# Geometric mask ahead of the output projection, another order at the boundary, and 24 constant products on TensorE: a decoder layer on one core

**Profile.** How to read it: one execution, slowest core, us unless ns; L and a number is a source line. 1 busy time by engine, 2 the same in 40 slices (tenths; PEclk the granted TensorE clock), 3 DMA queues, 4 the chain that set the end, 5 groups by cost and what they waited for, 6 DMA issues and landing times.

```text
span 432.3 us, 7667 instructions
## 1 busy us (share of the span) xinstructions
PE 356.0 (82%) x2321; PEld 253.1 (59%) x2338; DVE 341.3 (79%) x936; ACT 267.4 (62%) x532; POOL 139.0 (32%) x160
## 2 busy tenths in 40 slices
PE   1849898899988989889879553987998998999794
PEld 1725565555655556555656332666777777777573
DVE  4595989988998898988984738788888989888542
ACT  1254677776768767687685544476847567584542
POOL 1202234434454344332541222432333323332210
PEclk9988999999989999899998968698999999999899
DMA  8970021000000000000000000000000000000001
GB/s 219 271 248 2 2 74 51 0 14 15 12 14 0 14 13 14 14 2 14 12 14 14 0 1 1 2 0 0 14 13 14 13 26 2 25 12 14 12 26 37
DMA packets 13711, 13.43 MB, mean 31 GB/s; under 512 B 2007, under 2 KB 12887, under 8 KB 13543
## 3 DMA queue, kind: packets, MB, share of 16 engines
q1 hardware_dynamic: 13671, 12.94, 10.2%
HBM read 10.84 MB, written 2.10 MB: 30 GB/s over the span
## 4 chain that ended last, share of the span: by engine, by line
PE 40%; DVE 32%; issue 16%; ACT 7%; DMA 1%; POOL 1%; SPq 1%; DVEq 1%; ACTq 0%; POOLq 0%
PE wide L706 9%; PE bank L935 7%; PE wide L691 4%; PE wide L827 4%; DVE a_g_diag L1260 3%; DVE c_z L1039 3%; ACT c_q2T L472 2%; DVE c_hh L1048 2%; DVE a_att L1266 2%; PE wide L715 2%; DVE c_am L1061 2%; PE wide L796 2%; PE wide L819 2%; DVE a_rot_s L1212 2%; PE bank L721 1%
## 5 line engine op out<-in xcount | busy, mean ns | idle before, releaser
L407 POOL TENSOR_TENSOR c_h_lo<-c_hb,c_h_hi 128x512 fp32r<-128x512 f32 x32 | 41.0, 1280 | 78.7 <-ACT c_h_hi L461 73.4
L706 PE MATMUL wide<-had,c_h_hi 128*128 128x512 f32 x128 | 55.6, 434 | 7.3 <-ACT c_q2T L472 7.3
L706 PE MATMUL wide<-had,c_h_lo 128*128 128x512 f32 x128 | 52.7, 412 | 0.0
L691 PE MATMUL wide<-c_q_T,w_tern_all 128*128 128x256 bf16 x256 | 38.1, 293 | 10.2 <-DVE c_hh L1048 9.2
L935 PE MATMUL bank<-w_o,a_att 128*128 128x256 f32 x128 | 35.1, 421 | 11.6 <-DVE a_att L1266 10.6
L454 ACT ACTIVATE c_sl<-c_z 128x512 f32<-128x512 f32 x32 | 20.1, 629 | 33.3 <-DVE c_z L1039 33.2
L385 POOL TENSOR_TENSOR b_ev_in<-b_e_in,b_vT 128x256 f32<-128x256 f32 x16 | 21.9, 1372 | 47.9 <-ACT b_e_in L515 47.9
L691 PEld LDWEIGHTS wide<-c_q_T,w_tern_all 128*128 128x128 bf16 x256 | 24.5, 104 | 21.6 <-DVE c_hh L1048 11.4
L935 PEld LDWEIGHTS bank<-w_o,a_att 128*128 128x128 f32 x128 | 24.9, 204 | 17.3 <-DVE a_att L1266 13.0
L1039 DVE SCALAR_TENSOR_TENSOR c_z<-wide,w_scale,c_s_row 128x512 f32<-128x512 f32 x32 | 23.8, 744 | 13.0 <-PE wide L691 7.9
L706 PEld LDWEIGHTS wide<-had,c_h_hi 128*128 128x128 f32 x128 | 25.4, 198 | 14.1 <-issue 9.1
(11 more groups left out here) (186 smaller groups left out, 994.4 us busy)
## 6 DMA issues: line engine op xcount, KB each, us to landing
x_res<-in_x SPq DMA_DIRECT2D x4, 512.0 KB, 7.6
b_vT<-in_ctxT SPq DMA_DIRECT2D x16, 128.0 KB, 2.3
out<-c_yo SPq DMA_DIRECT2D x16, 128.0 KB, 1.7
w_raw_all<-in_wg SPq DMA_DIRECT2D x1, 1024.0 KB, 8.8
w_raw_all<-in_wu SPq DMA_DIRECT2D x1, 1024.0 KB, 10.9
w_raw_all<-in_wd SPq DMA_DIRECT2D x1, 1024.0 KB, 13.4
had_f<-in_h SPq DMA_DIRECT2D x1, 1024.0 KB, 4.9
w_o_raw<-in_Wo SPq DMA_DIRECT2D x4, 128.0 KB, 6.9
```

The costliest lines, as they stand in the source:

```text
L407: nc.gpsimd.tensor_tensor(h_lo[p][:, j::FQ, :], hb[j % 2][:, :].rearrange("c (m t) -> c m t", m=2), h_hi[p][:, j::FQ, :].bitcast(F32), ALU ...
L691: mm = nc.tensor.matmul(dst[:, m * TOK:(m + 1) * TOK], w[:, k * FF + blk * P:k * FF + blk * P + P], q_T[p][:, k * TOK:(k + 1) * TOK], star ...
L706: mm = nc.tensor.matmul(wide[:, 1 + i, m * 512:(m + 1) * 512], a[p][:, j + FQ * m, i * P:(i + 1) * P], had512[:, j, :], start=(j == 0 and ...
```

**Old kernel.**

- median of 3 runs: 436.88 us (436.78 to 437.34)
- profiled execution: 434.09 us, span of its core 432.3 us
- PE busy: 356.0 us (82%)
- DVE busy: 341.3 us (79%)
- ACT busy: 267.4 us (62%)
- POOL busy: 139.0 us (32%)
- mean granted clock of TensorE: 0.952 of 2.4 GHz

**Reference program.**

```python
x = x + attn(layernorm(x))            # 8 heads, 2 key heads, rotary, causal
x = x + wkv(layernorm(x), ctx_2048)   # scan over 128 time steps
x = x + ffn(layernorm(x))             # Hadamard, 8 bit and ternary quantisation

# attn: two softmaxes over the same values, mixed per head
out = softmax(where(causal, q @ k.T * scale, NEG)) @ v
geo = where(causal, qp[..., :, None] * kp[..., None, :], NEG)
out = out + scales * (softmax(geo) @ v - out)
return out @ Wo

# wkv, per channel
y_t = (e1 * aa + e2 * v_t) / (e1 * bb + e2)

# ffn, h_bitlinear = quantised(fwht(x)) @ ternary(w)
return h_bitlinear(silu(h_bitlinear(x, w_gate)) * h_bitlinear(x, w_up), w_down)
```

**Change tried.** The geometric scores are split: `geometric_mask`, the two mask products, is called for `m` in the round before, ahead of the output projection of `b`; `geometric` keeps the rest. In the 15 rounds in which sequences 0 to 14 are at that stage this moves two instructions of PE; for the last sequence the place stays.

At the boundary of the phases, POOL runs `normal(1, 1)` ahead of the last `b_rstd`; DVE runs `pair_scale(0, 0)` later, behind the statistics of sequence 14, and the scans of sequence 14 behind the statistics of sequence 15; PE runs the first `gate_up(0, 0, 0)` ahead of the last `keys` and `turn_x(1, 1)` behind it. Six groups of four `idle_work` products are put in: three around these steps, and one between the gate product and the up product in each of the steps j = 1 to 3 of the first pair.

```diff
@@ POOL body
+                    if b is not None and b[0] == NB - 1:
+                        normal(1, 1)
@@ POOL attention
                     body(*slots(r, NB, 5))
-                    if r == NB + 1:
-                        normal(1, 1)
@@ PE gate_up
                     for w, dst, s_free, s_done in ((w_tern[0], gate, "z", "g"), (w_tern[1], up, "h", "u")):
+                        if u == 0 and j and s_free == "h":
+                            idle_work(scoresT, 4)
                         need(pe, D[s_free], 4 * u + j)
@@ PE
-                def geometric(u, p):
+                def geometric_mask(u, p):
                     need(pe, A["eg"], u)
                     need(pe, B["en"], KC * (u - 1))
                     for g in range(2):
                         nc.tensor.matmul(geo[:, g * 512:g * 512 + 512], ident_b[:, :], mask_st[:, :],
                                          start=True, stop=True)
+
+                def geometric(u, p):
                     need(pe, A["stk"], u + 1)
@@ PE body
                         mm.then_inc(A["tq"], 1)
+                    if m is not None:
+                        geometric_mask(*m)
                     if m is not None and m[0] == NB - 1:
                         geometric(*m)
@@ PE body
                         context_out(*d)
-                    if b is not None and b[0] == NB - 1:
-                        turn_x(1, 1)
@@ PE feed
-                    if m is not None:
+                    if m is not None and m[0] > 0:
                         gate_up(*m, 0)
@@ PE attention
+                    if r == NB + 2:
+                        gate_up(0, 0, 0)
+                        idle_work(scoresT, 4)
                     body(*slots(r, NB, 5))
                     if r == NB:
                         transformed(0, 0)
+                    if r == NB + 2:
+                        idle_work(scoresT, 4)
+                        turn_x(1, 1)
+                        idle_work(scoresT, 4)
@@ DVE body
-                    if d is not None:
+                    if d is not None and d[0] != NB - 2:
                         scans(*d)
...
+                    if c is not None and c[0] == NB - 2:
+                        pair_scale(0, 0)
+                    if d is not None and d[0] == NB - 2:
+                        scans(*d)
@@ DVE attention
                     body(*slots(r + 1, NB, 7))
-                    if r == NB:
-                        pair_scale(0, 0)
```

More of the change, by code:

```diff
@@ L678, in _, with idle_work @@
                 pe.wait_ge(s_idn, 16)
+                def idle_work(dst, n):
+                    for _ in range(n):
+                        nc.tensor.matmul(dst[:, 0:P], ones[:, :], ones[:, :], start=True, stop=True)
                 def gate_up(u, p, j):
@@ L760, in turned_back @@
                     nc.tensor.matmul(turn_s[u], ones[:, :], dg[p][:, :], start=True, stop=True).then_inc(D["ts"], 1)
-                def idle_work(dst, n):
-                    for _ in range(n):
-                        nc.tensor.matmul(dst[:, 0:P], ones[:, :], ones[:, :], start=True, stop=True)
                 def context_out(u, p):
```

**Effect.** Faster: a run takes 3.0% less time than it did.

The changed kernel takes **423.51 us** (median of 4 runs, 422.08 to 426.11) against 436.83 us before (median of 4 runs, 436.15 to 437.34). The ratio is 0.9703, 95% interval 0.9654 to 0.9752. The profiled execution took 422.08 us, its span 420.3 us, against 434.09 and 432.3: 12.0 us less.

A forecast was written before the change was run, and what follows sets the result against it. The prediction took a ring to bound the attention rounds, PE and DVE waiting for each other, plus clock falls and waits at the phase boundary. 6.4 + 3.3 + 4.9 = 14.6 us off 436.88 gave 422.3 us, range 418 to 428.

The forecast's parts named there:

- the sum: Whole kernel: 6.4 us from moving the mask, 3.3 from the clock, 4.9 at the phase boundary; 14.6 us gained.
- the mask's term: PE's wait before the output projection takes the mask product: 0.43 us in each of 15 rounds, 6.4 us gained.
- the boundary's: Between the phases, reordered work and constants start the up product of step 1 at 256.3 instead of 261.20: 4.9 us gained.
- the clock's term: Attention rounds: halving the gap before the output projection removes two falls of PE's clock, 2 x 1.67 us: 3.3 us gained.
- the rival that the mask saves nothing: Attention rounds: DVE's own work sets the ring, so moving the mask gains nothing; 428.7 us, chance 0.02.
- the prediction's signs of being wrong: Output projection's wait ended by ACT's exponentials, a new DVE wait before `a_mx`, or a clock fall between 240 and 255.
- The clock stays as it was: Attention rounds: falls come as often as before, at other places; 425.6 us, chance 0.22.
- The boundary gives nothing: Phase boundary: PE's clock is low through it, so 4.5 of 4.9 us are lost; 426.8 us, chance 0.12.
- The slower one: Attention rounds: mask waits for ACT's exponentials ahead of the output projection, 0.57 us lost in each of 13; 439.4 us, chance 0.04.

The follow-up runs named there:

- fill at the start: Changed kernel plus 14 constant products in PE's long wait in the second round, ahead of its first mask; 418.74 us, ratio 0.9634.
- the kernel with both fills: Changed kernel plus 14 constant products before its first mask, 15 instead of 4 in the first pair's step 3, 12 in the third pair; 418.54 us, ratio 0.9555.
- the kernel with late exponentials: Changed kernel with ACT's `decays` moved behind the scores' exponential and the copy of `a_qkT`; 475.78 us, one run.

**Why the prediction was right, point by point.**

The forecast of 422.3 us lies 1.2 us below the measured 423.51, and the sum's 14.6 us above the 12.0 of the profiled executions. The mechanisms of the mask and of the boundary are shown. In the traces the three terms gave 5.1, 3.5 and 5.8 us where 6.4, 3.3 and 4.9 were predicted, and what the sum left out took 2.4 us. That the three come so near to their sum is in part luck: the mask's term was too large and the boundary's too small, and a fall that wasn't in the sum makes up a third of the clock's term. The prediction also took 0.2% for what a measurement can tell; the interval here is 0.5% to each side.

**The mask.** Right in mechanism, and in size in nine of the eleven full rounds: 0.43 us in each, both waits as worked out (0.39 and 0.20 us), and the rival that the mask saves nothing is out. The term assumed that every round has DVE's wait to give. Two don't. DVE's timeline of the changed kernel in the round with the cast:

```profile
124.21 1.22 DVE L1336 CAST had<-had_f 128x2048 fp32r<-128x2048 f32 x1
...
128.20 0.16 DVE L1198 TENSOR_TENSOR b_ve<-b_mv,b_ve 128x1 f32<-128x1 f32 x1
128.31 1.23 DVE L1207 TENSOR_REDUCE a_mx<-wide 128x8 f32<-128x1024 f32 x1
```

`a_mx` has no wait behind `b_ve`: DVE sets the time here, and an earlier PE is worth nothing. So the two long rounds take the same with the mask in its old place (13.71 and 13.83 us without a fall) and ahead (13.71 and 13.82). In the traces the mask gives 0.43 us in nine full rounds, 0.41 in the next and 0.86 in the two rounds at the start, 5.1 us in all, where 6.4 were predicted. The kernel with the mask alone can't be set against this term, since it has the clock's gain too: for both, 9.7 us were predicted and 5.6 measured by the ratio, 8.5 by the medians of all runs.

**The clock in the rounds.** This is the term whose parts were mis-sized: 3.3 us, twice the difference of two output projections, read off PE alone. The two falls happened to lie in the two rounds in which DVE has 1.2 to 1.3 us of extra work, which ran under the slow projection. With the clock up these rounds take 13.71 and 13.82 us (from 122.22 and from 174.32) instead of 14.90 and 14.92: 1.2 and 1.1, together 2.3 us, to which the mask adds nothing. The third fall, at 227 to 230 us, was worth 1.25 us (13.24 against 11.99) and wasn't in the sum; it brings the measured 3.5 us back to the forecast by chance, since the change doesn't touch the wait before it. In a round without extra work a fall costs 1.62 and 1.65 us, as predicted. That work in the gap is the cure at this place is shown by the constants put there instead of the mask. What the prediction hadn't priced is how much the falls in other places differ between executions of one kernel.

**The boundary.** Predicted 4.9 us, 5.8 in the traces. `a_att` of the last sequence gained 2.5 us on that of sequence 14 (2.1 predicted), the last `b_xn` 0.5 more (0.5), the steps to the up product 2.9 more (2.4). By its letter one of the prediction's signs of being wrong came, a fall between 240 and 255 us: it is at 254.6, in a kernel that is 13 us ahead by then, behind the wait of 3.04 us and past the boundary. In the boundary of this trace there was none. That is luck in part: in two of the nine traces with this order and the constants the last output projection is slow, as the rival feared, and costs 1.6 and 1.7 us. From the constants to the up product of step 1 there was none in the nine; the constants are worth 1.4 us there and cost nothing. The boundary alone, with its constants, gives 4.1 us by its ratio. The two parts measured apart make 9.7 us by their ratios and 15.2 by the medians of all runs, and together 13.3, so the totals don't tell whether they help each other. The traces do for their own stretches: the full rounds take 12.79 us and the boundary 21.92 us, whether one part is in the kernel or both.

**What the sum left out.** The start lost 0.4 us where the mask gives 0.9 us, since the clock is low for 14 us there (26 to 40) instead of 7 (29 to 36). In all seven traces with the mask ahead and no fill at the start such a stretch of some 14 us lies there, and in the four with the mask in its old place one of 7, 7, 10 and 14 us; whether the mask brings it stays open. The rest of the feed-forward part, behind the row of 1.5 us, lost 2.8 us. It runs the same code, and from the first `c_hh` on it took 173.1 us in this trace and 170.9 when measured again, against 171.9 before: so this is the execution and not the change. The prediction spoke only of falls that would go, not of those that come.

**The rivals.** "The clock stays as it was", 425.6 us, isn't far from the result but wrong in its place: behind the gap before the output projection no fall is left. "The boundary gives nothing" is out, though its first term, the slow output projection, is seen in two traces. The slower one, the mask behind late exponentials, is a true mechanism, and with the clock that it takes down it costs about twice the lateness of the projection (4.28 for 2.2 us a round), but its slack of 0.9 us wasn't used up in the full rounds. In the last one, where the place of the mask wasn't changed, it waits 0.82 us for `b_e_now`, as before.

**What to carry to other kernels.**

Work that PE does between two waits can be moved into the first of them at no cost, as long as what it needs is there in time: compare the end of its latest input with the end of the wait, and price both the lateness and the clock that a longer wait takes down. The price of a slow stretch is read off the engine that waits for it, in that round, not off the slow instruction, since other work may lie beneath. Where waits of about 1 us or more remain in a chain that is else dense, try constant products in them, and judge by medians, since one profile shows the falls of one execution only.

**What was unexpected of the hardware.**

- Executions of one and the same kernel differ in where the clock falls, and by more than usual: the kernel before took 430.33 to 441.97 us on one chip, the changed one 417.52 to 425.50 on another. The time goes with the granted clock: the kernel with both fills took 414.26 us at a mean clock of 0.999 and 421.38 at 0.972.
- In the kernel with late exponentials a wait of 2.2 us put the clock down in each round, although PE was busy for most of the rest; one of 0.84 us did so in 5 of 39 rounds of three traces (2, 2 and 1), one of 1.04 us in 2 of 10 traces, one of 0.39 us in none.
- A 104x1024 product of DVE takes 1.22 us if it starts 0.2 us before POOL's 128x256 one, and 1.71 us if it starts 0.07 us behind it; POOL's takes 1.54 us or 0.71 us.
